# Casting weight loads, bitwise sizes and signs, and later loads for later stages

### What is the reference?

```python
def ternary_quant(w_fp32, g=GROUP_SIZE):          # g = 64
    w = w_fp32.astype(jnp.bfloat16)
    w_g = w.reshape(-1, g)
    scale = jnp.clip(jnp.mean(jnp.abs(w_g), axis=-1, keepdims=True), 1e-08, None)
    q = jnp.clip(jnp.round(w_g / scale), -1, 1)
    w_hat = (q * scale).reshape(w.shape)
    return w + jax.lax.stop_gradient(w_hat - w)
...
xn = _layernorm(x, axis=-1)
x = x + _L0_attn_ref(xn, ...) + _L0_ffn_ref(xn, w_gate_up, w_proj)
xn = _layernorm(x, axis=-1)
x = x + _L1_attn_ref(xn, ...) + _L1_ffn_ref(xn, ...)
```

### What was edited?

The three weight pieces are loaded by GpSimd with a DMA that writes bf16, straight into the buffers of the bf16 copies; the f32 staging buffers and the three casts are gone. Sizes and signs are made by VectorE with bitwise operations on those bf16 values; a size is now the absolute value itself and not twice it, a sign is +2 or -2, the guard is halved accordingly. SyncE's load of the second half of x waits for the first weight piece. Loads of later stages are issued behind the broadcasts of the decays of chunks 0 and 1. The wait for these loads, the bias products of TensorE and the bias sum of VectorE move behind the start of the gated steps.

```diff
--- before.py
+++ after.py
@@ -17,6 +17,7 @@
 F32 = mybir.dt.float32
 BF16 = mybir.dt.bfloat16
 F16 = mybir.dt.float16
+U16 = mybir.dt.uint16
 ALU = mybir.AluOpType
 ACT = mybir.ActivationFunctionType
 AX = mybir.AxisListType
@@ -335,7 +336,6 @@
 
         return mem.bitcast(BF16)
 
-    stage = [g.arena_c[:, 0:2048], g.arena_c[:, 2048:4096], g.arena_a[:, 3090:5138]]
     wb = [half_words(g.arena_d[:, 1024 * i:1024 * (i + 1)]) for i in range(3)]
     size = [half_words(g.xs_mem[:, 1024 * i:1024 * (i + 1)]) for i in range(3)]
     signed = [half_words(m) for m in (g.zs_mem[:, 0:1024], g.zs_mem[:, 1024:2048], g.arena_d[:, 3072:4096])]
@@ -346,14 +346,14 @@
     fgt, flt = (g.yacc[:, D * i:D * (i + 1)].bitcast(BF16).rearrange("p (t d) -> p t d", d=D) for i in range(2))
     bf2 = g.yacc[:, 0:D]
     unseen2 = g.hacc[:, 0:QB]
-    bv_cols = g.hsil[:, 1, :].rearrange("p (k q) -> p k q", k=GROUPS)
+    bv_cols = g.arena_a[:, 3090:3602].rearrange("p (k q) -> p k q", k=GROUPS)
     fsum, fhalf, fneg = (g.fstat[:, i:i + 1] for i in range(3))
     alog, aexp = g.astat[:, 0:1], g.astat[:, 1:2]
 
     ld_gu, ld_win, ld_conv, ld_small, ld_ffn = (
         [sem(f"ld_gu{i}") for i in range(pieces)], sem("ld_win"), sem("ld_conv"), sem("ld_small"), sem("ld_ffn"))
-    size_ready, sign_ready, wb_ready, sums_ready, scale_ready = (
-        sem("size_ready"), sem("sign_ready"), [sem(f"wb_ready{i}") for i in range(pieces)], sem("sums_ready"), sem("scale_ready"))
+    size_ready, sign_ready, sums_ready, scale_ready = (
+        sem("size_ready"), sem("sign_ready"), sem("sums_ready"), sem("scale_ready"))
     guarded, kept, sized, joined, diff_ready, quantised = (
         sem("guarded"), sem("kept"), sem("sized"), sem("joined"), sem("diff_ready"), [sem(f"quantised{i}") for i in range(pieces)])
     fsum_ready, fsum_full, f_ready = sem("fsum_ready"), sem("fsum_full"), sem("f_ready")
@@ -368,17 +368,17 @@
 
     def load(sp, x_loaded):
 
-        gu = g.w_gate_up.rearrange("(k p) h -> k p h", p=P)
         xin = g.u.rearrange("(t p) d -> p t d", p=P)
         sp.dma_start(g.x[:, 0:TT, :], xin[:, 0:TT, :]).then_inc(x_loaded[0], 16)
-        sp.dma_start(stage[0], gu[0]).then_inc(ld_gu[0], 16)
         sp.dma_start(g.cw[:, :, :].rearrange("p i w -> p (i w)"), g.conv_w).then_inc(ld_taps, 16)
+        sp.wait_ge(ld_gu[0], 16)
         sp.dma_start(g.x[:, TT:2 * TT, :], xin[:, TT:2 * TT, :]).then_inc(x_loaded[1], 16)
-        sp.dma_start(stage[1], gu[1]).then_inc(ld_gu[1], 16)
         sp.dma_start(g.win[:, :, :], g.W_in.rearrange("(k p) n -> p k n", p=P)).then_inc(ld_win, 16)
         for dst, src in ((g.cb[:, :], g.conv_b), (g.dtb[:, :], g.dt_bias), (alog, g.A_log)):
             sp.dma_start(dst, src).then_inc(ld_conv, 16)
-        sp.dma_start(stage[2].rearrange("p (j d) -> p j d", d=D), g.w_proj.rearrange("(j p) d -> p j d", p=P)).then_inc(ld_gu[2], 16)
+
+    def load_later(sp):
+
         sp.dma_start(st_f, g.w_ffn.rearrange("(k p) o -> p k o", p=P)).then_inc(ld_ffn, 16)
         for dst, src in (
             (g.wo0[:, :, :], g.W_out0.rearrange("(i p) n -> p i n", p=P)),
@@ -397,6 +397,13 @@
             (bf2, g.b_ffn.partition_broadcast(P)),
         ):
             sp.dma_start(dst, src).then_inc(ld_small, 16)
+
+    def load_as_bf16(pool):
+
+        gu = g.w_gate_up.rearrange("(k p) h -> k p h", p=P)
+        pool.dma_start(wb[0], gu[0]).then_inc(ld_gu[0], 16)
+        pool.dma_start(wb[1], gu[1]).then_inc(ld_gu[1], 16)
+        pool.dma_start(wb[2].rearrange("p (j d) -> p j d", d=D), g.w_proj.rearrange("(j p) d -> p j d", p=P)).then_inc(ld_gu[2], 16)
 
     def small_loaded(engine):
 
@@ -438,16 +445,6 @@
 
         engine.wait_ge(made, made_count)
 
-    def to_bf16(act, p):
-
-        act.wait_ge(ld_gu[p], 16)
-        nc.scalar.copy(wb[p], stage[p]).then_inc(wb_ready[p], 1)
-
-    def to_bf16_early(dve, p):
-
-        dve.wait_ge(ld_gu[p], 16)
-        nc.vector.tensor_copy(wb[p], stage[p]).then_inc(wb_ready[p], 1)
-
     def first_root(pool):
 
         pool.wait_ge(first_var, 1)
@@ -468,14 +465,16 @@
         nc.gpsimd.tensor_copy(g.mask2[:, :], unseen2).then_inc(bo_joined, 1)
         nc.gpsimd.tensor_tensor(g.bo[:, :], g.bo[:, :], bf2, ALU.add).then_inc(bo_joined, 1)
 
-    def sizes(act, p):
-
-        act.wait_ge(ld_gu[p], 16)
-        nc.scalar.activation(size[p], stage[p], ACT.Abs, scale=2.0).then_inc(size_ready, 1)
-
-    def signs(act, p):
-
-        nc.scalar.activation(signed[p], stage[p], ACT.Sign).then_inc(sign_ready, 1)
+    def sizes(dve, p):
+
+        dve.wait_ge(ld_gu[p], 16)
+        nc.vector.tensor_scalar(size[p].bitcast(U16), wb[p].bitcast(U16), 0x7FFF, None, ALU.bitwise_and).then_inc(size_ready, 1)
+
+    def signs(dve, p):
+
+        dve.wait_ge(ld_gu[p], 16)
+        nc.vector.tensor_scalar(signed[p].bitcast(U16), wb[p].bitcast(U16), 0x8000, 0x4000, ALU.bitwise_and,
+                                ALU.bitwise_or).then_inc(sign_ready, 1)
 
     def means(act, p):
 
@@ -523,7 +522,8 @@
     def keep(dve, p):
 
         dve.wait_ge(scale_ready, 4 * (p + 1))
-        nc.vector.tensor_scalar(scale[p], scale[p], 1e-8, None, ALU.max).then_inc(guarded, 1)
+        dve.wait_ge(size_ready, p + 1)
+        nc.vector.tensor_scalar(scale[p], scale[p], 0.5e-8, None, ALU.max).then_inc(guarded, 1)
         dve.wait_ge(guarded, p + 1)
         nc.vector.tensor_tensor(size[p], size[p], scale[p], ALU.is_gt).then_inc(kept, 1)
 
@@ -533,7 +533,7 @@
         engine.wait_ge(sized, p + 1)
         ops.tensor_tensor(signed[p], size[p], signed[p], ALU.mult).then_inc(joined, 1)
         engine.wait_ge(joined, p + 1)
-        engine.wait_ge(wb_ready[p], 1)
+        engine.wait_ge(ld_gu[p], 16)
         ops.tensor_tensor(signed[p], signed[p], wb[p], ALU.subtract).then_inc(diff_ready, 1)
         engine.wait_ge(diff_ready, p + 1)
         ops.tensor_tensor(quantised_to[p], wb[p], signed[p], ALU.add).then_inc(quantised[p], 1)
@@ -740,6 +740,8 @@
                         sp.wait_ge(over_chunk, c - 1)
                     sp.dma_start(g.bca[c % 2].rearrange("p h t -> p (h t)"), g.acum_d[c, :].partition_broadcast(P)).then_inc(
                         bca_loaded[c % 2], 16)
+                    if c == 1:
+                        setup.load_later(sp)
             part_ready = (q1_ready, q2_ready, q3_ready)
 
             def stack_q(s):
@@ -821,6 +823,7 @@
                     evacuated(pool, ("turn", s, k))
                     nc.gpsimd.tensor_tensor(g.xlo[:, k, :], g.xnT[:, k, :], g.xhi[:, k, :], ALU.subtract).then_inc(xlo_ready, 1)
 
+            setup.load_as_bf16(pool)
             setup.constants(pool)
             setup.first_root(pool)
             setup.tap_matrices(pool)
@@ -1041,28 +1044,22 @@
                         take[kind](span, i)
 
 
-            setup.sizes(act, 0)
-            setup.signs(act, 0)
             setup.means(act, 0)
             for k in range(KD):
                 take_turned(0, k)
-            setup.sizes(act, 1)
-            setup.signs(act, 1)
             setup.means(act, 1)
             setup.decay_rates(act)
             take_dt(0)
             take_conv(0, 0)
             take_conv(0, 1)
-            setup.sizes(act, 2)
             take_conv(0, 2)
-            setup.signs(act, 2)
             take_conv(0, 3)
             setup.means(act, 2)
             take_conv(0, 4)
             take_conv(0, 5)
-            setup.to_bf16(act, 2)
-            setup.small_loaded(act)
             for s in range(SPANS):
+                if s:
+                    setup.small_loaded(act)
                 decay_exponents(TT * s, range(NH))
                 if s == 0:
                     take_tap_sum(0)
@@ -1440,18 +1437,22 @@
 
             setup.first_norm_stats(dve, x_loaded)
             setup.first_norm(dve)
-            setup.to_bf16_early(dve, 0)
+            setup.sizes(dve, 0)
+            setup.signs(dve, 0)
             dve.wait_ge(x_loaded[1], 16)
             layer_norm_stats(nc, dve, g, span_of_x(1), 0, 1, ln_stat, ln_var)
             setup.keep(dve, 0)
             setup.signed_scale(dve, 0)
+            setup.sizes(dve, 1)
             setup.straight_through(dve, nc.vector, 0)
-            setup.to_bf16_early(dve, 1)
+            setup.signs(dve, 1)
             setup.keep(dve, 1)
             setup.signed_scale(dve, 1)
             setup.rates(dve)
             step_sizes(0)
             convolve_pair(0)
+            setup.sizes(dve, 2)
+            setup.signs(dve, 2)
             setup.straight_through(dve, nc.vector, 1)
             by_token(0)
             convolve_pair(2)
@@ -1460,7 +1461,6 @@
             setup.keep(dve, 2)
             setup.signed_scale(dve, 2)
             setup.straight_through(dve, nc.vector, 2)
-            setup.out_bias(dve)
             for s in range(SPANS):
                 if s:
                     layer_norm1()
@@ -1551,6 +1551,8 @@
                         low_part(j - 1)
                     if s == 0 and 0 < j <= TT:
                         normalise_next(j - 1)
```

(5 more changed lines are left out.)

### What does the profiler show before the change?

The page is one execution under the profiler, slowest core; times in us unless marked ns, Lnnn a source line. Parts: engine busy times, 40 slices in busy tenths (PEclk is TensorE's granted clock), DMA queues, the critical chain, the costliest instruction groups (busy, mean ns, idle before and its releaser), DMA issues. The chain is left out here.

```text
span 262.0 us, 4981 instructions; the slowest of 8 cores (257.5 to 262.0 us)
## 1 busy us (share of the span) xinstructions
PE 218.9 (84%) x1742; PEld 137.6 (53%) x1743; DVE 206.6 (79%) x439; ACT 169.5 (65%) x328; POOL 50.9 (19%) x66
## 2 busy tenths in 40 slices
PE   0249979769889985999976989979998988999894
PEld 0124334434445573874432775868774665655562
DVE  2399999978999999698569999997867966688401
ACT  1599997997799991362897898600345464455560
POOL 3325065002300023331021101345305000000000
PEclk9998999997999999799999799999979999999999
DMA  6999732200003023020000021199005950000000
GB/s 159 279 300 294 215 78 94 83 0 0 0 3 80 18 69 80 1 79 3 0 0 3 3 80 34 38 127 114 5 2 125 129 57 3 0 23 4 3 4 20
DMA packets 12821, 17.06 MB, mean 65 GB/s; under 512 B 2742, under 2 KB 10742, under 8 KB 12534
## 3 DMA queue, kind: packets, MB, share of 16 engines
q1 hardware_dynamic: 12796, 16.74, 28.2%
HBM read 12.51 MB, written 0.29 MB: 49 GB/s over the span
## 5 line engine op out<-in xcount | busy, mean ns | idle before, releaser
L1700 PE MATMUL mm<-xnT,win 128*128 128x512 f32 x80 | 36.5, 601 | 0.7 <-DVE x L1278 0.7
L1722 PE MATMUL mm<-xparts,wguT 128*128 128x512 f16 x128 | 30.1, 395 | 1.4 <-ACT zs_mem L1076 1.3
L1700 PEld LDWEIGHTS mm<-xnT,win 128*128 128x128 f32 x80 | 14.8, 193 | 17.5 <-issue 15.8
L1722 PEld LDWEIGHTS mm<-xparts,wguT 128*128 128x128 bf16 x128 | 12.8, 101 | 18.0 <-issue 4.6
L897 ACT ACTIVATE arena_b<-arena_b,dtok 128x128 f32<-128x128 f32 x64 | 20.9, 396 | 1.9 <-DMA arena_b<-acum_d 1.9
L1348 DVE CUSTOM_DVE_ANT_0 hacc<-mm,mask 128x512 bf16<-128x512 f32 x25 | 16.7, 687 | 3.4 <-PE mm L1786 3.2
L1549 DVE TENSOR_TENSOR h<-hsil,mm 128x512 f32<-128x512 f32 x16 | 10.8, 681 | 7.1 <-ACT hsil L1117 4.3
L810 POOL TENSOR_TENSOR arena_d<-arena_d 128x256 f32<-128x256 f32 x7 | 5.6, 795 | 55.3 <-ACT arena_d L1143 55.3
L2023 PE MATMUL bank_s<-xs_mem,arena_c 128*32 128x128 f32 (+3 forms) x384 | 15.6, 254 | 0.7 <-ACT h L1008 0.7
L800 POOL TENSOR_TENSOR hacc<-hacc,hsq 128x512 f32<-128x512 f32 x6 | 7.8, 1295 | 43.3 <-ACT hsq L1110 28.6
L1235 DVE SCALAR_TENSOR_TENSOR arena_a<-arena_a,cw 128x512 f32<-128x512 f32 x21 | 15.7, 752 | 0.5
(11 more groups left out here) (259 smaller groups left out, 568.4 us busy)
## 6 DMA issues: line engine op xcount, KB each, us to landing
arena_b<-acum_d SPq DMA_DIRECT2D x8, 512.0 KB, 4.7
arena_c<-in_w_gate_up SPq DMA_DIRECT2D x2, 1024.0 KB, 11.1
arena_a<-arena_a SPq DMA_DIRECT2D x12, 128.0 KB, 5.7
arena_b<-arena_a SPq DMA_DIRECT2D x12, 128.0 KB, 6.1
win<-in_W_in SPq DMA_DIRECT2D x1, 1312.0 KB, 16.8
x<-in_u SPq DMA_DIRECT2D x2, 512.0 KB, 7.4
arena_a<-in_w_proj SPq DMA_DIRECT2D x1, 1024.0 KB, 18.6
wqkvT<-in_W_qkv SPq DMA_DIRECT2D x1, 768.0 KB, 9.6
```

Source lines behind the costliest of these rows:

```text
L1700: last = nc.tensor.matmul(bank_of(tile)[0:cols, :], g.win[:, k, c0:c0 + cols], g.xnT[:, k, :], start=(k == 0), stop=(k == KD - 1))
L1722: last = nc.tensor.matmul(bank_of(tile), g.wguT[:, k, col:col + P], part[:, k, :], start=(k == 0 and part is g.xhi), stop=(k == KD - 1 and ...
```

### How fast was the old version?

| | before |
|---|---|
| time, median of 3 runs | 263.65 us (263.38 to 263.75) |
| span of the profiled execution (its slowest core) | 262.0 us |
| busy PE, DVE, ACT, POOL | 84%, 79%, 65%, 19% |
| DVE busy in 10 to 20, 20 to 30, 30 to 40 us | 6.98, 9.79, 9.90 us |
| ACT busy in the same stretches | 10.00, 9.91, 8.87 us |
| DMA share in the same stretches | 0.95, 0.88, 0.50 |

### What happened to the run time?

Change in run time: +3.9%.

The changed kernel takes 274.49 us (273.6 to 274.72), the kernel before 263.7 us beside it: a ratio of 1.0393 with a 95% interval of 1.0352 to 1.0435. The profiled execution of the changed kernel has a span of 272.7 us against 262.0 us.

A forecast was written before the change was run, and what follows sets the result against it. VectorE was taken to bound the first 53 us; +1.5 us passes, -1.6 us overlap, -0.4 us bias sum and +1.5 us later x gave about +1.0 us, plus a few tenths for GpSimd: forecast 264.2 us, range 261.3 to 267.2 us.

The forecast's parts named there:

- total of 1.0 us: Sum over VectorE's chain to the first gated product: passes +1.5, GpSimd overlap -1.6, bias sum -0.4, later x +1.5 us.
- the few tenths for GpSimd: Before ScalarE squares the first hidden tile: late small loads leave GpSimd some 8 us of work, adding a few tenths.
- VectorE sets the pace, ScalarE has slack: First 53 us: VectorE works almost without a gap from 13.51 to 52.77 us; time taken from ScalarE brings little by itself.
- x lands 1.5 us later: Second half of x waits for the first weight piece, then shares DMA engines with two more: 1.5 us straight into the chain.
- VectorE's passes, 2.8 us more and one cast of 1.22 us less: On VectorE behind the arrival of x: four bitwise passes at 0.69 us gained, one cast lost, +1.5 us.
- 1.6 us back from GpSimd's overlap: Second convolution pair on VectorE: GpSimd's later products no longer overlap it, 5.64 us against the first pair's 4.04 us, -1.6 us.
- Earlier broadcasts gate only ScalarE: Decay broadcasts come 3 to 4 us earlier but gate only ScalarE, whose start is then held by VectorE's step sizes.
- late small loads cost a few tenths: GpSimd has some 8 us of work, 4.64 us of it products, before ScalarE's first hidden-tile square: a few tenths added.
- Bias products cost nothing: On TensorE, the bias products fall into a stretch where it waits for VectorE, at no cost.
- The strongest way to the other side: Casting loads land as early as plain ones, x is not late, overlap and broadcast gains count in full: kernel ends at 261.8 us.

### Why was the prediction wrong?

The prediction said 264.2 us, within 261.3 to 267.2 us; measured were 274.49 us. The main cause of the loss is that VectorE, which sets the pace of the first 60 us, got the second half of x at 20.9 us instead of 13.7 us (medians of eight cores), and then lost 3 us more to sizes that came too late for TensorE; the eighth product of the gated layer stood 10.1 us later (69.5 to 79.6 us). The sum was not added up right either: the kernel before at 263.65 us, its total of 1.0 us and the few tenths for GpSimd give about 264.9 us and not 264.2 us. That is small beside the miss.

- **VectorE sets the pace, ScalarE has slack: right.** ScalarE's busy time fell from 169.5 to 158.0 us and bought nothing. It had little idle time before (busy 10.00 and 9.91 us of the stretches 10 to 20 and 20 to 30 us), but VectorE did not wait for it.
- **x lands 1.5 us later: the failed step.** This was the term most mis-sized: it measured 7.2 us. The mechanism, a new wait and then sharing, was right; the sharing was taken for a small addition. With the wait kept and the other two weight pieces held until x had landed, x landed at 14.0 us, within 0.3 us of the kernel before, and 4.7 us after its issue instead of about 11 us. With the wait alone taken out it landed at 17.5 us. So the sharing alone costs 3.8 us, the wait alone almost nothing, and the wait behind which x meets the sharing another 3.4 us. In the kernel before all loads went in one order, x ahead of the second and third piece; from GpSimd's queue those two pieces were issued by 3.6 us, ahead of an x issued at 9.74 us. In time, taking out the wait gained 3 us where the sizes were early (median span of the cores at a mean granted clock of 0.93 or more: 266.6 to 263.65 us).
- **VectorE's passes, 2.8 us more and one cast of 1.22 us less: right.** The bitwise passes took 0.67 to 0.69 us each where GpSimd was quiet.
- **1.6 us back from GpSimd's overlap: right in kind, smaller in size.** The second convolution pair fell from 5.64 to 4.07 us against core 2 of the kernel before, but from 5.28 us at the median of the eight cores. GpSimd's products now run later, from 60.37 us on core 7, and there two passes of VectorE ahead of its first product took 1.51 and 1.52 us instead of 1.23 us. With the sizes of the third piece made earlier the way from x to the first product was 38.3 us, 1.2 us shorter than before.
- **Earlier broadcasts gate only ScalarE, and late small loads cost a few tenths: no cost seen.** ScalarE's first decays waited for no broadcast, and its first square of a hidden tile, at 68.08 us on core 7, did not wait for GpSimd, whose work was done at 65.5 us.
- **The sum left out the order on VectorE.** Sizes of the third piece moved from ScalarE, where they were ready before TensorE's group sums (it waited 0.34 us), to a place behind 4.04 us of convolution. TensorE waited 4.88 us, then ran the next eight projections in 5.39 us where it took 3.60 us once the sizes came early, and VectorE stood 3.13 us. With the sizes and signs of the third piece ahead of the first convolution pair the way from x to the first product was 3.0 us shorter (38.3 instead of 41.3 us), and those cores ended 7.55 us above the kernel before, where the changed kernel is 9.5 us above it (on another chip). Where the wait of x was out too, the same swap was worth 5.25 us (268.9 to 263.65 us), by a median of only four cores; why that is more than 3 us is not shown.
- **Bias products cost nothing: wrong by about 2 us.** The wait for VectorE into which they were to fall was short, 1.05 us with the products at their old place, and they take 1.9 us and stand exactly where TensorE would go on: first to eighth product went from 15.2 to 17.4 us, and back to 15.2 us with them at their old place. The run that put them back also put back the later loads, ScalarE's wait and the bias sum, so that it is the products is read from the place of the gain: first to third product fell from 4.3 to 2.3 us, the rest kept its length. The whole move was nearly neutral: put back, it cost 2.5 us ahead of the first product, mostly as GpSimd's products then overlapped VectorE's passes again.
- **The strongest way to the other side** assumed casting loads that leave x in time. They did not. Even without the wait, with early sizes and with the later loads and bias products at their old place, the kernel with casting loads took 266.8 us against 263.99 us, a ratio of 1.0106 (1.0064 to 1.0149), and x still landed at 17.35 us. That these remaining 2.8 us are the 3.7 us of x is argued from the milestones; no run had both casting loads and an early x with its weights in time.

Why the casting loads did not relieve the DMA engines is read from the queue rows of the two pages (packets, MB, share of 16 engines' span). Before:

```profile
q1 hardware_dynamic: 12796, 16.74, 28.2%
```

Changed:

```profile
q1 hardware_dynamic: 11468, 13.60, 22.5%
q0 software_dynamic: 1328, 1.57, 4.4%
```

The hardware queue gave up 28.2% of 262.0 us less 22.5% of 272.7 us, 12.5 us of all 16 engines; the software queue took 4.4% of 272.7 us, 12.0 us, for the same pieces. These are times of packets, and where two queues share the engines they overlap: over 9.7 to 21 us core 2 moved 306 GB/s at a DMA share of 0.96 before, and 231 GB/s at 1.09 after. A stretch without overlap says the same: with the other two pieces held, only casting packets were in flight on core 5 from 6 to 8 us, and they filled the engines (share 0.96) at 139 GB/s of bf16 written. Half the bytes were written, but the engines were held as long. The Trainium skill, on its page DMA: Bandwidth & Descriptors, section SWDGE vs HWDGE vs iDMA, says that the two kinds of queue feed different queues inside each engine, between which it takes turns. By that rule a load on SyncE's queue no longer goes ahead of the weight pieces by being issued first, and the trace agrees: without the wait x was issued at 1.85 us, ahead of the second and third piece, and landed at 17.5 us (median), 3.8 us later than from the one queue.

### What carries over to other kernels?

Moving work off an engine with slack buys nothing; ask first what the engine that sets the pace waits for, and before a wait goes in front of that data, look at what transfers it will then meet. Loads on one queue had an order here, and moving some to a second queue took it away: with no rival transfer in flight the load landed in time in spite of its wait. When a producer moves to another engine, look up at which place of that engine's program it lands and who reads it: a 0.7 us pass behind 4 us of other work cost a multiple of itself.

### What did the runs show of the hardware?

- Casting DMAs of f32 to bf16 took 12.0 us of packet time of the 16 DMA engines for three 1 MB pieces, against 12.5 us for the plain ones, and alone in flight they filled the engines (share 0.96) at 139 GB/s written, where plain loads moved 306 GB/s at the same share: no gain from halving what is written.
- TensorE's wait of 4.88 us on core 7 was followed by slower matmuls: group sums of 0.61 to 0.63 us each instead of 0.38 us, eight projections in 5.39 us instead of 3.60 us, at a mean granted clock of 0.66 over 40 to 50 us, a mixture of 2.4 and 1.2 GHz. On the eight cores waits of 3.5 to 5.0 us were followed by 4.5 to 5.5 us for the eight projections: the cost of the idle stretch went on behind it.
- VectorE's bitwise passes on 2048 uint16 values took 0.68 us alone, and 1.03 and 1.10 us while GpSimd multiplied tensors in SBUF; six convolution steps 4.04 us alone and 4.6 to 5.6 us beside it. The Trainium skill, on its page SBUF — State Buffer, section SBUF: two separate sides, says that such instructions of VectorE and those of GpSimd lock a shared pair of ports, each for a whole instruction; the longer passes agree with it, though no run shows the lock itself.
